# Conv taps loaded as one row per layer, spread by TensorE and folded by VectorE

**Profiler page.** How to read it: one execution, slowest core, us unless ns; L and a number is a source line. 1 busy time by engine, 2 the same in 40 slices (tenths; PEclk the granted TensorE clock), 3 DMA queues, 4 the chain that set the end, 5 groups by cost and what they waited for, 6 DMA issues and landing times. The chain is left out here.

```text
span 430.7 us, 5291 instructions; the slowest of 8 cores (426.8 to 430.7 us)
## 1 busy us (share of the span) xinstructions
PE 374.8 (87%) x1646; PEld 248.0 (58%) x1646; DVE 342.1 (79%) x375; ACT 273.7 (64%) x632; POOL 297.3 (69%) x192
## 2 busy tenths in 40 slices
PE   8737998998998998988998976996999989888696
PEld 3424565565565565545665664864666657556375
DVE  1179989999999999989999999944657665575914
ACT  3498499498598598579489586452664557325423
POOL 0289899999999999999999999652434344311300
PEclk9976999999999999999999998999999999999989
DMA  5577197299399694592373491006100000000000
GB/s 152 147 191 207 43 253 214 56 200 312 81 240 288 226 264 99 140 265 88 86 270 87 133 257 54 2 0 200 46 0 2 0 2 2 0 2 0 1 2 24
DMA packets 21923, 49.91 MB, mean 116 GB/s; under 512 B 3044, under 2 KB 11080, under 8 KB 21896
## 3 DMA queue, kind: packets, MB, share of 16 engines
q1 hardware_dynamic: 21896, 49.58, 41.9%
HBM read 48.98 MB, written 0.59 MB: 115 GB/s over the span
## 5 line engine op out<-in xcount | busy, mean ns | idle before, releaser
L295 POOL TENSOR_TENSOR hs<-hs,Cb 128x960 f32<-128x960 f32 (+1 forms) x96 | 181.2, 1929 | 11.9 <-DVE hs L584 9.6
L753 PE MATMUL psY<-hs,eye 128*128 128x320 f32 (+1 forms) x512 | 142.0, 427 | 1.6 <-POOL hs L295 1.6
L584 DVE TENSOR_TENSOR_SCAN hs<-dA,psB 128x960 f32<-128x960 f32 (+1 forms) x72 | 130.3, 1836 | 0.6 <-ACT dA L434 0.6
L753 PEld LDWEIGHTS psY<-hs,eye 128*128 128x128 f32 x512 | 97.9, 193 | 40.9 <-POOL hs L295 4.8
L434 ACT ACTIVATE dA<-dt,A 128x319 f32<-128x319 f32 x184 | 86.3, 546 | 0.0
L564 DVE TENSOR_TENSOR psB<-Bb,psV 128x960 f32<-128x960 f32 (+1 forms) x70 | 67.6, 994 | 0.1
L959 POOL TENSOR_TENSOR pr<-pr,rinv 128x512 f32<-128x512 f32 x32 | 33.4, 1044 | 47.6 <-DVE rinv L1428 47.5
L283 POOL TENSOR_TENSOR dB<-Bb,dtu 128x960 f32<-128x960 f32 x24 | 53.8, 2242 | 0.0
L584 DVE TENSOR_TENSOR_SCAN hs<-psB,dB 128x960 f32<-128x960 f32 x24 | 51.5, 2148 | 2.1 <-issue 1.7
L1294 ACT ACTIVATE pr<-at_S,nmax 128x256 f32<-128x256 f32 x64 | 29.7, 473 | 19.4 <-DVE nmax L1422 19.4
L701 PE MATMUL psP<-xn,big 128*128 128x320 f32 x128 | 36.3, 436 | 6.4 <-issue 4.3
(11 more groups left out here) (188 smaller groups left out, 528.2 us busy)
## 6 DMA issues: line engine op xcount, KB each, us to landing
Bb<-bc_rows SPq DMA_DIRECT2D x38, 480.0 KB, 7.2
Cb<-bc_rows SPq DMA_DIRECT2D x30, 480.0 KB, 12.5
Cb<-bc_rows SPq DMA_DIRECT2D x10, 384.0 KB, 9.2
big<-in_cw SPq DMA_DIRECT2D x4, 512.0 KB, 8.5
Bb<-bc_rows SPq DMA_DIRECT2D x7, 160.0 KB, 8.9
wq<-in_wq SPq DMA_DIRECT2D x2, 512.0 KB, 10.2
wo<-in_wo SPq DMA_DIRECT2D x2, 512.0 KB, 12.3
Cb<-bc_rows SPq DMA_DIRECT2D x6, 160.0 KB, 13.4
```

Of the source, the lines that this page charges most:

```text
L295: nc.gpsimd.tensor_tensor(hs[:, r, 0:n, t0:], hs[:, r, 0:n, t0:], Cb[:, U % 2, n0:n0 + n, t0:], ALU.mult).then_inc(z_done, 1)
L584: nc.vector.tensor_tensor_scan(hs[:, (U * NP + i) % HRING, 0:n].rearrange("p n t -> p (n t)"), decays, drive, 0.0, ALU.mult, ALU.add).then ...
L753: last = nc.tensor.matmul(psY[:, t0:T], eye[:], hs[:, (U * NP + i) % HRING, m, t0:], start=False, stop=(n0 + m == NS - 1))
```

**Starting point.**

| what | value |
|---|---|
| time, median of 3 runs | 431.76 us (430.96 to 432.01) |
| the profiled execution's own time | 432.51 us |
| its span, core 4, the slowest | 430.7 us |
| TensorE matmuls busy | 374.8 us (87%) |
| VectorE busy | 342.1 us (79%) |
| ScalarE busy | 273.7 us (64%) |
| GpSimd busy | 297.3 us (69%), of it 7.1 us in three folds |
| taps to landing, 4 transfers of 512 KB | 8.5 us, the median |

**Computes.**

```python
def mamba_block(x, ip_w, cw, cb, xp_w, dtp_w, dtp_b, A_log, Dp, op_w):
    xz = jnp.einsum('bsd,ed->bse', x, ip_w)
    xi, z = jnp.split(xz, 2, axis=-1)
    ...
    conv = conv_general_dilated(xt, cw[:, None, :], (1,), [(DC_ - 1, 0)], feature_group_count=DI_) + cb[:, None]
    xi = jax.nn.silu(conv.transpose(0, 2, 1))
    xdbl = jnp.einsum('bse,fe->bsf', xi, xp_w)
    dt, Bm, Cm = jnp.split(xdbl, [DR_, DR_ + DS_], axis=-1)
    dt = jax.nn.softplus(jnp.einsum('bsr,er->bse', dt, dtp_w) + dtp_b)
    dA = jnp.exp(dt[..., None] * A)
    dBu = dt[..., None] * Bm[:, :, None, :] * xi[..., None]
    ...   # h = da * h + dbu over the tokens, y = sum over s of h * c
    y = (y + xi * Dp) * jax.nn.silu(z)
    return jnp.einsum('bse,de->bsd', y, op_w)
```

**Modification.** The taps of a layer come as one row of 4 KB onto one partition (0 or 32) of a buffer that is not yet in use. `spread_taps` multiplies a row of ones with it, so that every partition of psB[l % 2] holds the row, and VectorE's `fold` multiplies it with the input weights into `cw`. The four spreads stand in TensorE's order around the front of step 0: 0 and 1 where `keep_warm(2)` stood, 2 ahead of `x_proj(0)`, 3 ahead of `dt_proj(0, 0)`; the spreads of B wait for all four folds. VectorE folds layers 1 to 3 behind `normalise(0)`. GpSimd folds nothing any more, and its `skip_weights(0)` and `(1)` stand ahead of `times_u`. The input weights of layers 1 to 3 come in two halves, the gate halves behind the first step's rows.

```diff
--- before.py
+++ after.py
@@ -120,6 +120,8 @@
         dB = sb("dB", [P, PRING, max(SIZES), T])
         hs = sb("hs", [P, HRING, max(SIZES), T])
         yg = sb("yg", [P, NH, T])
+        rows = [hs[32 * (l % 2):32 * (l % 2) + 1, 5 - l // 2 * 2:7 - l // 2 * 2].rearrange("p r n t -> p (r n t)")[:, 0:DC * DI]
+                for l in range(L)]
         w1, w2, pre = hs[0:CD, HRING - 1, 0, 0:P], hs[:, HRING - 1, 1, 0:P], hs[:, HRING - 1, 2, 0:B * SC]
 
         psB = [ctx.enter_context(nc.psum_tensor(f"psB{i}", [P, 2 * BANK], fp32)) for i in range(2)]
@@ -132,6 +134,8 @@
         a_in, z_in = sem("a_in"), sem("z_in")
         front_in = [sem(f"front_in{l}") for l in range(L)]
         proj_in = [sem(f"proj_in{l}") for l in range(L)]
+        taps_in, gates_in = sem("taps_in"), sem("gates_in")
+        taps_spread = sem("taps_spread")
         later_in = sem("later_in")
         rows_stored = sem("rows_stored")
         b_in = [sem(f"b_in{g}") for g in range(NG)]
@@ -181,13 +185,10 @@
             sp.dma_start(H[:, 0, SC:T], dram["xT"][:, 0]).then_inc(x_in[0], 16)
             for dst, src in ((ones[:], dram["ones"]), (ch[:], dram["ch"])):
                 sp.dma_start(dst, src).then_inc(small_in, 16)
+            for l in range(L):
+                sp.dma_start(rows[l], dram["cw"](l)).then_inc(taps_in, 16)
             sp.dma_start(ip[:, 0, 0:DI], dram["ip"][0][:, 0:DI]).then_inc(front_in[0], 16)
-            sp.dma_start(cw[:, 0], dram["cw"](0)).then_inc(front_in[0], 16)
             sp.dma_start(ip[:, 0, DI:], dram["ip"][0][:, DI:]).then_inc(z_in, 16)
-
-            def front_weights(l):
-                for dst, src in ((ip[:, l], dram["ip"][l]), (cw[:, l], dram["cw"](l))):
-                    sp.dma_start(dst, src).then_inc(front_in[l], 16)
 
             def proj_weights(l):
                 for dst, src in ((Wxp[:, l], dram["xp"][l]), (Wdt[DTROW:DTROW + DR + 1, l], dram["dtw"][l]),
@@ -242,13 +243,14 @@
             proj_weights(0)
             sp.dma_start(eye[:], dram["eye"]).then_inc(eye_in, 16)
             sp.dma_start(H[:, 1, SC:T], dram["xT"][:, 1]).then_inc(x_in[1], 16)
-            front_weights(1)
-            front_weights(2)
+            for l in range(1, L):
+                sp.dma_start(ip[:, l, 0:DI], dram["ip"][l][:, 0:DI]).then_inc(front_in[l], 16)
             for f in range(STEPS):
                 spread(f)
+                if f == 0:
+                    for l in range(1, L):
+                        sp.dma_start(ip[:, l, DI:], dram["ip"][l][:, DI:]).then_inc(gates_in, 16)
                 if f + 1 < L:
-                    if f + 1 > 2:
-                        front_weights(f + 1)
                     proj_weights(f + 1)
                 elif f + 1 == L:
                     for dst, src in dram["later"]:
@@ -295,12 +297,6 @@
                 nc.gpsimd.tensor_tensor(hs[:, r, 0:n, t0:], hs[:, r, 0:n, t0:], Cb[:, U % 2, n0:n0 + n, t0:],
                                         ALU.mult).then_inc(z_done, 1)
 
-            def fold(l):
-
-                pool.wait_ge(front_in[l], 16 * 2)
-                nc.gpsimd.tensor_tensor(cw[:, l], ip[:, l, 0:DI].unsqueeze(1).broadcast_to([P, DC, DI]), cw[:, l],
-                                        ALU.mult).then_inc(folded, 1)
-
             def skip_weights(l):
 
                 if l >= 2:
@@ -309,15 +305,12 @@
                                         ch[:, l, CH_D:CH_D + NH].unsqueeze(2).broadcast_to([P, NH, P]),
                                         ALU.mult).then_inc(dg_set, 1)
 
-            pool.wait_ge(folded, 1)
-            fold(1)
-            for h in range(NH):
-                times_u(0, h)
-            fold(2)
             pool.wait_ge(small_in, 16 * 2)
             pool.wait_ge(eye_in, 16)
             skip_weights(0)
             skip_weights(1)
+            for h in range(NH):
+                times_u(0, h)
             for U in range(STEPS):
                 f = U + 1
                 drive(U, 2)
@@ -330,8 +323,6 @@
                 for i in range(2 if U == 0 else 1, 7):
                     times_c(U, i)
                 if U % B == 0 and 2 <= U // B + 1 < L:
-                    if U // B + 1 > 2:
-                        fold(U // B + 1)
                     skip_weights(U // B + 1)
                 times_c(U, 7)
                 drive(U, 10)
@@ -527,6 +518,13 @@
                 nc.vector.scalar_tensor_tensor(xn[:, DC - 1:], seq(f), ch[:, l, CH_NORM:CH_NORM + 1], psP[U_RMS][:, 0:T],
                                                ALU.mult, ALU.mult).then_inc(xn_ready, 1)
 
+            def fold(l):
+
+                dve.wait_ge(taps_spread, l + 1)
+                dve.wait_ge(front_in[l], 16)
+                nc.vector.tensor_tensor(cw[:, l], ip[:, l, 0:DI].unsqueeze(1).broadcast_to([P, DC, DI]),
+                                        psB[l % 2][:].rearrange("p (k e) -> p k e", e=DI), ALU.mult).then_inc(folded, 1)
+
             def gate(U, h):
                 t0 = first_needed(U)
 
@@ -604,11 +602,11 @@
             nc.vector.tensor_copy(H[:, :, 0:SC], psP[1][:, 0:B * SC].rearrange("p (b t) -> p b t", t=SC)
                                   ).then_inc(pre_act, 1)
             dve.wait_ge(small_in, 16 * 2)
-            dve.wait_ge(front_in[0], 16 * 2)
-            nc.vector.tensor_tensor(cw[:, 0], ip[:, 0, 0:DI].unsqueeze(1).broadcast_to([P, DC, DI]), cw[:, 0],
-                                    ALU.mult).then_inc(folded, 1)
+            fold(0)
             dve.wait_ge(consts_set, 1)
             normalise(0)
+            for l in range(1, L):
+                fold(l)
             spread_out(0)
             drive_spread(0)
             scan(0, 0)
@@ -666,7 +664,17 @@
 
                 data = hs[:, 0, 0:2].rearrange("p n t -> p (n t)")
                 for _ in range(n):
-                    nc.tensor.matmul(psB[1][:, 0:BANK], data[:, 0:P], data[:, 0:BANK], start=True, stop=True)
+                    nc.tensor.matmul(psY[:], data[:, 0:P], data[:, 0:BANK], start=True, stop=True)
+
+            def spread_taps(l):
+
+                if l >= 2:
+                    pe.wait_ge(folded, l - 1)
+                lo = 32 * (l % 2)
+                for b in range(2):
+                    last = nc.tensor.matmul(psB[l % 2][:, b * BANK:(b + 1) * BANK], ones[lo:lo + 1, :],
+                                            rows[l][:, b * BANK:(b + 1) * BANK], start=True, stop=True)
+                last.then_inc(taps_spread, 1)
 
             pe.wait_ge(idle_set, 1)
             keep_warm(2)
@@ -674,12 +682,13 @@
             nc.tensor.matmul(psP[0][:, 0:B * SC], w1, ctxT[:], start=True, stop=True).then_inc(pre_mm, 1)
             pe.wait_ge(pre_act, 1)
             nc.tensor.matmul(psP[1][:, 0:B * SC], w2, pre, start=True, stop=True).then_inc(pre_mm, 1)
-            keep_warm(2)
+            pe.wait_ge(small_in, 16 * 2)
+            pe.wait_ge(taps_in, 16 * L)
+            spread_taps(0)
             pe.wait_ge(pre_act, 2)
 
             pe.wait_ge(consts_set, 1)
             pe.wait_ge(zero_set, 1)
-            pe.wait_ge(small_in, 16 * 2)
 
             def use(f, q):
 
@@ -707,6 +716,8 @@
                 bank = use(f, U_Z[h])
                 if f == 0:
                     pe.wait_ge(z_in, 16)
+                elif f == B:
+                    pe.wait_ge(gates_in, 16 * (L - 1))
                 nc.tensor.matmul(bank[:, t0:T], ip[:, f // B, DI + h * P:DI + (h + 1) * P], xn[:, DC - 1 + t0:],
                                  start=True, stop=True).then_inc(proj_done, 1)
 
@@ -799,16 +810,19 @@
                 last.then_inc(heads_done, 1)
 
             rms(0)
-            keep_warm(2)
+            spread_taps(1)
             in_x(0, 0)
             in_x(0, 1)
+            spread_taps(2)
             x_proj(0)
             in_z(0, 0)
             in_z(0, 1)
+            spread_taps(3)
             dt_proj(0, 0)
             dt_proj(0, 1)
 
             pe.wait_ge(eye_in, 16)
+            pe.wait_ge(folded, L)
             for g in SELECTED:
                 spread(g)
 
@@ -1558,8 +1572,7 @@
 
         def taps(l):
 
-            s = ins["cw"][l:l + 1].rearrange("a k e -> a (k e)").broadcast_to([P, DC * DI])
-            return s.rearrange("p (k e) -> p k e", e=DI)
+            return ins["cw"][l:l + 1].rearrange("a k e -> a (k e)")
 
         bc = nc.dram_tensor("bc_rows", (STEPS, 2 * NS, T), fp32).ap()
         dram = dict({k: ins[k] for k in ("eye", "ones", "ctxT", "pre_w1", "pre_w2", "xT", "ip", "xp", "dtw",
```

**Predicted.** The prediction took VectorE's stream, from its first scan on, to bound the phase; -1.1 + 1.3 + 1.9 = +2.1 us on that scan, and it predicted 433.7 us, range 431.6 to 435.4 us.

**Outcome.** The edit cost 1.3% of the run time.

The changed kernel takes 437.77 us (437.29 to 438.08) against 431.88 us, both medians of four runs: ratio 1.0132, 95% interval 1.0102 to 1.0162, slower by 5.7 us (4.4 to 7.0). That is almost three times the forecast 2.1 us, and outside the range of 431.6 to 435.4 us. A few executions of any of these kernels, left out of the ratios, fell into a slower state in which the cores of one die have a lower clock. The profiled execution took 437.29 us, its slowest core 435.5 us.

The account below looks back on a forecast made before the run.

Parts of the forecast that it names:

- the forecast 2.1 us: At the first scan: -1.1 us at in_x, +1.3 us ahead of x_proj, +1.9 us ahead of dt_proj, +2.1 us in sum.
- VectorE's stream bounds the first phase, and what counts is when it starts: From 23 to 262 us VectorE hardly waits, so the start of its scan, at 26.01 us before, sets the time.
- Each spread costs 1.88 us like a filler, and spreads 0 and 1 take the fillers' places: On TensorE around step 0's front: each spread is two matmuls of 512 columns, 1.88 us, as keep_warm was.
- The order of the spreads: In TensorE's order: in_x starts 1.1 us earlier, spread 2 costs 1.3 us, spread 3 costs 1.9 us.
- GpSimd's saved folds buy little, since VectorE doesn't wait for it: On GpSimd: three folds removed, claimed to gain little because VectorE doesn't wait for GpSimd; no time was given.
- VectorE's added folds fall into idle time: On VectorE ahead of its first copy: three added folds, some 1.2 us each, fit into 10.3 us of idle time.

**Why the prediction was wrong.**

**The main cause of the 5.7 us: the spreads have one row, and matmuls on one row did not keep TensorE at 2.4 GHz.** In the first stage the change puts one-row matmuls where full-height fillers stood. On core 4 the granted clock then fell to 0.54 at 9 to 12 us and 0.50 up to 16 us (1.2 GHz) though the profile shows TensorE busy all of that time; the second spread took 3.78 us instead of 1.9, the input projection 7.52 us instead of 4.58. The kernel before with nothing changed but two pairs of fillers cut from 128 rows to one took 1.0089 times as long (+3.9 us). The changed kernel with its spreads on 128 rows (of zeros) took 0.9973 times the kernel before. Between one row and 128 in the changed kernel lie 7.0 us in the median start of the first scan (35.4 and 28.4 us).

Point by point:

- *VectorE's stream bounds the first phase, and what counts is when it starts.* The first half held, but there is more to it than the start: of 7.8 us lateness of core 4's first scan, 3.9 us reached the end of the phase.
- *Each spread costs 1.88 us like a filler, and spreads 0 and 1 take the fillers' places.* This is the step that failed. Columns and number of matmuls are the same, so at one clock the price is right (1.95 to 1.98 us measured at 2.4 GHz). The filler's other work, holding the clock for the input projection behind it, was put at nothing. It was worth some 7 of the 7.9 us missed at the first scan; the other 0.9 us is what the 128-row spreads leave there beyond 2.1 us (28.4 against 25.4 us), with the first spread at half speed on four cores. The sign to catch it in the diff was the shape: operands of 1 partition in place of 128. The Trainium skill, "TensorE: Matmul & The Clock Gate", Part 1 on the clock gate, says that the clock goes by how busy TensorE has been; read as busy time in a profile, that would have kept this kernel at 2.4 GHz. The measurement decides: busy 3.00 of 3 us, and half the clock.
- *The order of the spreads: 1.1 us won at the input projection, 1.3 lost ahead of x_proj, 1.9 lost ahead of dt_proj, 2.1 us in all.* Right where the clock held. With 128-row spreads, on the four cores that had the full clock from the first spread on, the first scan came 2.1 us behind the kernel before (27.27 to 27.61 us, against a median of 25.4 us). The terms partly cancel their errors: on core 3, against the same core of the kernel before, 0.8 us were won at the input projection (11.04 and 11.85 us), 1.0 and 1.7 us lost ahead of x_proj and dt_proj, and 0.3 us more behind dt_proj.
- *GpSimd's saved folds buy little, since VectorE doesn't wait for it.* Wrong in size. Without the fold of layer 3, which stands in the middle of GpSimd's stream at 178 us, the kernel before took 0.9950 times its time, 2.2 us less. The prediction passed over this line of VectorE's waits in the kernel before, the longest single one behind the first copy:

```profile
DVE hs L584 <- issue: 1.7, 1, 1.7
```

On core 3 that wait is 0.94 us, put down to nothing; it ends right behind a drive computed by GpSimd. A wait of 0.72 us for TensorE's sums follows, and the sums need GpSimd's products, so the releaser named was a stage too near. Both vanished with the fold. In the changed kernel the lateness falls at this spot by 2.4 us on core 4 and 1.6 us on core 3.
- *VectorE's added folds fall into idle time.* Right in the main: the four took 1.22 us each ahead of the first copy, but on core 4 TensorE waited 0.33 us for the last of them before the spreads of B.

So two errors pulled in opposite directions. By the medians of the eight cores the first scan is 10.0 us late where 2.1 were forecast, so 7.9 us were missed; and about half of the 10.0 us is had back later, the span being 5.1 us longer. That the total missed by less than the mechanism did is luck. Of what comes back, the fold of layer 3 is shown. Another 1.7 us come back before the first gate (10.0 us late, then 8.3). Being late is not what does it: with one-row fillers in the kernel before the first scan is 3.6 us late, and the span is 3.6 us longer; with 128-row spreads in the changed kernel it is 2.9 us late, and 1.6 us at the first gate. The changed kernel differs from the kernel with one-row fillers in two ways that could do it: GpSimd has no folds in the first stage, and ScalarE's first decays start further ahead of the first scan (3.6 us on core 4, 30.23 and 33.81 us, against 1.6 us before, 24.44 and 26.01 us). No run separates these. About 1.4 us more is had back in the second phase; no run isolates that, it stays open.

The clock's fall costs a second time. The 16 matmuls that spread B (32 rows) took 5.81 us on core 4 instead of 3.7 (0.53 and 3.14), with the granted clock at 0.50 from 30 us on. With 128-row taps spreads they took 4.12 us on that core, so 1.7 us of it come with the one-row spreads. But 32-row matmuls don't hold the clock themselves: it fell under them with 128-row taps spreads too, on core 3 with TensorE shown busy throughout:

```profile
24.00:26.00 2.00, 2.00 (x11) 0.84 0.95 219
26.00:28.00 2.00, 2.00 (x6) 0.50 1.02 380
```

From the start of B's spreads to the first scan core 4 takes 5.04 us with one-row spreads (28.77 to 33.81) and 4.29 us with 128-row ones (25.12 to 29.41), so only 0.8 us of the first scan's lateness lies here. Fillers of 32 rows let the clock fall as one-row fillers did (437.59 us, a single time), which bears out that these short operands count for little.

**What to carry to other kernels.**

A matmul that stands where a filler stood has to do the filler's work too: look at its rows, not only its columns and its place. Before calling a spread by a one-row matmul cheap, ask what clock the full matmuls behind it will get, and read their mean duration and the granted clock, not the busy share. And an engine whose waits are small in the profile of before can still be held up by another's extra 2.4 us at one spot: follow an unexplained gap, even one of 1.7 us, two stages back.

**What the runs showed of the hardware.**

TensorE, busy without a gap, fell from 2.4 to 1.2 GHz at about 9 us when the work in front was one or 32 rows high (granted clock 0.54 and 0.55 in 9 to 12 us), and was back at 2.4 GHz (1.00 in 20 to 24 us on core 4) with the full-height matmuls of the input projection running. All 24 cores of the three executions with such short matmuls in front had the input projection at 6.09 to 7.59 us; with 128 rows at the same places it took 4.58 us on all 16 cores of the kernel before and of the changed kernel with 128-row spreads. Full height did not always hold the clock through a wait: in the kernel before without layer 3's fold, whose fillers have 128 rows, two of the eight cores had the input projection at 6.26 us, with TensorE idle just before it (core 5):

```profile
12.52 6.26 PE L702 MATMUL psP<-xn,big 128*128 128x320 f32 x16 [1.86 <-DVE xn L525]
```

The kernel before came through a wait of 2.14 us at this place on core 4 with the clock kept.

Whether a core had 2.4 GHz at the first spread differed from core to core of one execution: with 128-row spreads the first took 1.95 us on four cores and 3.5 to 3.7 us on four. And the granted clock can miss the slow level ahead of a core's first change: on the changed kernel's core 3 it reads 1.00 in this row,

```profile
12.00:16.00 4.00, 4.00 (x6) 1.00 0.24 69
```

while the spread and the input projection there ran at half speed:

```profile
11.96 3.78 PE L675 MATMUL psB<-hs,ones 1*128 1x512 f32 x4
...
15.67 7.16 PE L710 MATMUL psP<-xn,big 128*128 128x320 f32 x16
```

The Trainium skill, "TensorE: Matmul & The Clock Gate", Part 1, warns that clock events in a trace are not fully reliable; this trace agrees. The duration of one matmul of known shape is the surer witness.
